# A quantised product folded into the attention stages on both sides of it, and input loads in two groups

## The chip, the cores and the metric

One core of a Trainium2 chip runs the whole network. The metric is the device time of one execution in microseconds (us). Engines: TensorE (PE; PEld is its weight load), VectorE (DVE), ScalarE (ACT), GpSimd (POOL) and SyncE (SP), which issues most DMAs.

## The reference

Four layers, each a cross attention and a feed-forward part, with a residual addition after each. x is 32 x 128 x 128 (batch, token, channel), the context 32 x 77 x 128, all float32.

```python
x = x + L0_xattn(layernorm(x), ctx, ctx)          # 16 heads
x = x + L0_ffn(layernorm(x))                      # causal self-attention, then 8 dense experts
x = x + L1_xattn(layernorm(x), ctx, ctx)          # relu on q, k, v and the output
x = x + L1_ffn(layernorm(x))                      # 16 routed experts with a capacity, top 2
x = x + L2_xattn(layernorm(x), ctx, ctx)
x = x + L2_ffn(layernorm(x))                      # quantised product, below
x = x + L3_xattn(layernorm(x), ctx, ctx, side)    # 8 heads, probabilities kept by a top-32 mask
x = x + L3_ffn(layernorm(x))                      # product with W plus a low-rank adapter

def L2_ffn(x, weight_int8, weight_scale, bias):
    x_scale = max(abs(x).max() / 127.0, 1e-5)     # one scale over ALL of x
    x_int8 = clip(round(x / x_scale), -128, 127)
    return (x_int8 @ weight_int8.T) * x_scale * weight_scale.T + bias
```

What matters here: the scale of the quantised product needs the maximum over all normalised rows, so no code can be made before the last quad of the third cross attention (`L2x`) has been summed and normalised.

## The kernel before

x stays in SBUF for the whole run, tokens on the partitions. The batch of 32 is worked on in eight quads of four. The program is a list of stages, `PHASES = ["L0x", "L0s", "L0m", "L1x", "L1a", "L1b", "L2x", "L2n", "L2f", "L3"]`: cross attention 0, self-attention and experts of layer 0, cross attention 1, routing (`L1a`) and experts (`L1b`) of layer 1, cross attention 2, norm and quantised product of layer 2, and the masked attention with the final product. Every engine has its own instruction list, written out by hand and walked in order; engines wait for each other with semaphores (`Signal`, counted per quad). Each stage starts on every engine when the last quad of the one before has been summed (`phase_start`, L505).

Start: SP issues all input loads in a row (L358 to L405), and TensorE and VectorE wait for the whole lot (`loaded`, L1475 and L1967). TensorE then transposes the context (L1973), ScalarE copies it (L917), and a chain of three small products between TensorE and VectorE (L1976 to L1496) makes the adapter's weight. VectorE's first statistics (L970) follow.

Cross attention (`tiled_body` on VectorE and ScalarE, `tiled` on TensorE, `tiled_stage` on GpSimd): a body per quad with four steps u. In each step TensorE makes the scores of the next (batch, head group) (L1763), VectorE takes their maxima in two halves (L1100) and packs them (L1109, L1111), TensorE transposes the maxima and makes the transposed scores (L1782, L1785), ScalarE takes the exponential (L827), TensorE sums the values (L1799) and VectorE divides (L1116, L1120). Beside it GpSimd normalises the quad after next (L515, L518, L564, L566). In `L2x` GpSimd also gathers the routed experts' rows into `picked` (L557), which VectorE adds to x before the statistics (`combine`, L1397). The bodies of most quads stand in a loop; VectorE's holds two bodies and runs twice.

`L2n` (L1565 to L1570): per quad VectorE's statistics (L970, L976), rstd on GpSimd, the normalised rows into `r` (L982) and their absolute maximum into `amax`. `L2f`: the maximum over partitions and the scale through two small matmuls (L1518 to L1527), then per quad three VectorE steps to codes (L1573 to L1578), a bf16 transposition on TensorE (L2032), ScalarE's copy (L962), the product (L2036), its scaling (L1580), the bias (L1583) and the sum into x (L1585). Each quad waits for the one before.

`L3` (`masked_stage` on all engines): bodies as in the cross attention, over ten values of g; body g holds attention of quad g, the values and norms of g-1, the final product of g-2, and the statistics and norm of g+2.

Of the kernel before, what the change touches and what calls it, by code (L numbers as in the profile page):

```python
# [19 lines left out]
I8 = mybir.dt.int8  # L20
I32 = mybir.dt.int32
ALU = mybir.AluOpType
# [13 lines left out]
DVE_SETUP = 27  # L36
# [7 lines left out]
PHASES = ["L0x", "L0s", "L0m", "L1x", "L1a", "L1b", "L2x", "L2n", "L2f", "L3"]  # L44
# [45 lines left out]
def program(nc, a, out):  # L90
    ctx = ExitStack()
    with ctx:
# [99 lines left out]
        picked = r[:, 0:16, :].rearrange("t b c -> t (b c)").rearrange("t (i n c) -> t i n c", i=2, c=D)  # L192

        lora = arena3[:, 0:310]
        t4 = arena3[0:4, 320:320 + D]
        t50 = arena3[0:50, 448:448 + D]
# [55 lines left out]

        loaded = ctx.enter_context(nc.semaphore("loaded"))
        ctx_loaded = ctx.enter_context(nc.semaphore("ctx_loaded"))
# [21 lines left out]
        ln = LayerNorm("", L0x=1, L0s=2, L0m=1, L1x=1, L1a=1, L2x=1, L2n=1, L3=1)  # L276
# [3 lines left out]
        tr_ps = signal("tr_ps", **every(1, L0m=1, L1a=1, L2f=1))  # L280
        nT_done = signal("nT_done", L0x=1, L0s=1, L1x=1, L2x=1, L0m=1, L1a=1, L2f=1)
# [28 lines left out]
        o_ps = signal("o_ps", L0x=1, L0s=1, L1x=1, L2x=1, L2f=1, L3=1)  # L310
        ctok_loaded = ctx.enter_context(nc.semaphore("ctok_loaded"))
        lin_done = signal("lin_done", L0x=1, L1a=1, L1x=1, L2x=1, L2f=3)
# [31 lines left out]
        normed_q = signal("normed_q", L2f=2)  # L344
# [11 lines left out]
        def _(sp):  # L356
            def load(dst, src):
# [4 lines left out]
            sp.dma_start(arena1[0:SC, 0:B * D].rearrange("k (b c) -> k b c", b=B),  # L362
                         a["ctx"].rearrange("b k c -> k b c")).then_inc(ctx_loaded, 16)
            load(ident[:], a["ident"])
            load(ones[:], a["ones"])
            load(before[:], a["before"])
            load(small[:, 0:16], a["headsel"])
            load(lin[:, 0, :], a["causal"][0])
            load(lin[:, 1, :], a["causal"][1])
            load(small[:, 16:24], a["headsel3"])  # L370
            load(xn[:, 0:2, :], a["lower"].rearrange("p (u c) -> p u c", u=2))
            load(x[:], a["x"].rearrange("b t c -> t b c"))
            for l in range(3):
# [4 lines left out]
                if l < 2:  # L378
                    load(bvo[:, l, 0, :], a[f"bv{l}"].partition_broadcast(128))
                    load(bvo[:, l, 1, :], a[f"bo{l}"].partition_broadcast(128))  # L380
            load(wself[:, 0:3, :], a["c_attn"].rearrange("c (i d) -> c i d", i=3))
            load(wself[:, 3, :], a["c_proj"])
            load(lnw[:, 0:1], a["ln1"].rearrange("(c o) -> c o", o=1))
            load(lnw[:, 1:2], a["ln2"].rearrange("(c o) -> c o", o=1))
# [3 lines left out]
            load(w1, a["w1"])  # L388
            load(w2, a["w2"].rearrange("(k f) c -> f k c", f=128))
# [10 lines left out]
            load(lora[0:50, 182:310], a["up_auxT"])  # L400
            early[0] = N_LOADS[0]
# [109 lines left out]
        def _(pool):  # L511
# [90 lines left out]

            def tiled_stage(p):
# [24 lines left out]
                body(0, 0)  # L628
                with pool.Fori(0, 2) as i:
# [5 lines left out]
            def masked_stage():  # L635
# [12 lines left out]

                def add_beta(g):
                    if g is not None:  # L650
                        wait_apart(pool, ln_att.normed.at(p, g, 0), pool_passed)
# [10 lines left out]
                def body(g, par):  # L662
                    if there(g - 2):
                        norm_out(g - 2)
# [1414 lines left out]
```

## Time and profile before

| | us |
|---|---|
| timed runs, median of three | 2119.8 |
| lowest and highest | 2101.3 and 2120.2 |
| the profiled execution | 2095.9 |
| its span, first to last instruction | 2093.9 |

| engine | busy, us | share of the span |
|---|---|---|
| PE | 1631.4 | 78% |
| DVE | 1287.4 | 61% |
| ACT | 748.1 | 36% |
| POOL | 505.6 | 24% |

The shares are means over ten stages with different limits, so they don't say what a change in one stage is worth; the windows and the timeline at the stages' ends do. The mean granted clock of TensorE in this execution is 0.855 of full speed.

### The profile page before, as it was taken

What the parts mean: (1) busy time and instruction counts of PE and PEld (TensorE: products, weight loads), DVE (VectorE), ACT (ScalarE), POOL (GpSimd) and SP (SyncE); (2) the same over time, 40 slices, a digit from 0 to 9 for tenths busy, and PEclk for the clock granted to TensorE, in tenths of its full rate; (3) what the DMA queues carried; (4) which work ended last, traced back from release to release, by engine and by line L of the source; (5) the groups of instructions that cost most, each with busy time, mean ns of one, the idle gap of its engine ahead of it and who ended that gap; (6) DMA issues with size and microseconds to landing.
All of it is one profiled execution on the core that took longest, in us unless ns stands there. A gap on an engine that the chain in (4) does not pass through costs nothing.

```text
span 2093.9 us, 59887 instructions
## 1 busy us (share of the span) xinstructions
PE 1631.4 (78%) x22633; PEld 1136.3 (54%) x22633; DVE 1287.4 (61%) x5731; ACT 748.1 (36%) x1177; POOL 505.6 (24%) x677
## 2 busy tenths in 40 slices
PE   1789867999898989969889656599268893169995
PEld 0466643555455666646666434477146662047774
DVE  1355545878777998965455555399346665546564
ACT  0244422323233666644334212143133341035442
POOL 0211112212101323223121244300454311023343
PEclk9998977999999999979889766699578896579997
DMA  7100000000000000010000000154110000000000
GB/s 215 47 3 2 3 2 1 15 9 8 9 14 16 20 19 19 19 35 2 3 3 3 11 24 21 40 154 123 50 30 15 8 3 1 0 2 8 13 12 17
DMA packets 65960, 52.37 MB, mean 25 GB/s; under 512 B 6587, under 2 KB 58203, under 8 KB 65555
## 3 DMA queue, kind: packets, MB, share of 16 engines
q1 hardware_dynamic: 61587, 41.66, 7.2%
q0 software_dynamic: 4096, 6.86, 1.1%
q8 instruction: 193, 3.16, 0.6%
q14 instruction: 84, 0.69, 0.1%
HBM read 33.26 MB, written 16.78 MB: 24 GB/s over the span
## 4 chain that ended last, share of the span: by engine, by line
PE 65%; DVE 14%; issue 11%; ACT 5%; POOL 2%; SPq 2%; DVEq 1%; DMA 0%; ACTq 0%; POOLq 0%
PE ps L1799 11%; PE ps L1763 9%; PE ps L1782 7%; PE ps L1940 3%; PE ps L1667 3%; DVE arena L1373 3%; PE ps L1858 3%; ACT arena L742 3%; PE ps L1870 3%; PE ps L1684 2%; PE ps L1592 2%; PE ps L1750 2%; PE ps L1734 2%; PE ps L1965 2%; SPq L358 2%
## 5 line engine op out<-in xcount | busy, mean ns | idle before, releaser
L1100 DVE TENSOR_REDUCE nm<-ps 128x8 f32<-128x616 f32 (+1 forms) x256 | 231.1, 903 | 289.3 <-PE ps L1763 283.4
L827 ACT ACTIVATE pt<-ps 77x2048 f32<-77x2048 f32 (+1 forms) x128 | 240.0, 1875 | 272.9 <-PE ps L1785 272.9
L1763 PE MATMUL ps<-arena 32*128 32x308 f32 (+1 forms) x1024 | 245.6, 559 | 41.1 <-DVE nm L1100 21.7
L1782 PE MATMUL ps<-arena 32*77 32x128 f32 (+1 forms) x4096 | 203.2, 317 | 16.9 <-ACT mT L749 16.9
L1373 DVE MATCH_REPLACE8 arena<-top,arena 128x77 f32<-128x77 f32 x1024 | 214.8, 223 | 0.3
L1782 PEld LDWEIGHTS ps<-arena 32*77 32x77 f32 (+1 forms) x4096 | 146.5, 175 | 67.4 <-ACT mT L749 32.4
L1375 DVE MAX8 top<-arena 128x8 f32<-128x77 f32 x1024 | 156.3, 223 | 0.4
L1116 DVE RECIPROCAL rcd<-ps 128x128 f32<-128x128 f32 x128 | 122.3, 955 | 55.4 <-PE ps L1799 53.0
L515 POOL TENSOR_SCALAR veps<-mv 128x4 f32<-128x4 f32 x72 | 13.9, 193 | 572.4 <-DVE mv L976 571.6
L1799 PE MATMUL ps<-pt,arena 77*32 77x128 f32 (+1 forms) x4096 | 142.7, 281 | 6.9 <-DVE arena L1120 6.9
L1799 PEld LDWEIGHTS ps<-pt,arena 77*32 77x32 f32 (+1 forms) x4096 | 107.0, 112 | 73.5 <-issue 72.5
L1799 PE MATMUL ps<-pt,onesx 77*32 77x128 f32 (+1 forms) x4096 | 141.6, 281 | 0.0
L1763 PEld LDWEIGHTS ps<-arena 32*128 32x128 f32 x1024 | 87.0, 207 | 100.4 <-issue 93.6
L1870 PEld LDWEIGHTS ps<-arena 128*128 128x128 f32 x1024 | 124.8, 193 | 28.1 <-issue 28.1
L1785 PE MATMUL ps<-mT,rsel 32*77 32x128 bf16 (+1 forms) x2048 | 129.0, 232 | 0.0
L1870 PE MATMUL ps<-arena 128*128 128x128 f32 x1024 | 125.2, 276 | 0.0
L1592 PE MATMUL ps<-ident,xn 128*128 128x128 f32 x208 | 41.9, 335 | 101.9 <-issue 74.2
L749 ACT ACTIVATE mT<-ps 128x128 bf16<-128x128 bf16 x128 | 35.8, 280 | 238.7 <-PE ps L1771 238.4
L1799 PEld LDWEIGHTS ps<-pt,onesx 77*32 77x32 f32 (+1 forms) x4096 | 119.3, 113 | 0.7
L791 ACT ACTIVATE pt<-ps 77x1024 f32<-77x1024 f32 x64 | 65.3, 1020 | 106.5 <-PE ps L1669 106.5
L600 POOL COPY arena<-arena 77x128 f32<-77x128 f32 (+1 forms) x96 | 23.9, 289 | 298.2 <-PE ps L1799 165.5
L1592 PEld LDWEIGHTS ps<-ident,xn 128*128 128x128 f32 x208 | 27.5, 167 | 118.1 <-issue 106.3
(262 smaller groups left out, 3140.9 us busy)
## 6 DMA issues: line engine op xcount, KB each, us to landing
arena<-aw_in SPq DMA_DIRECT2D x32, 308.0 KB, 2.9
to_experts<-zrow SPq DMA_DIRECT2D x1, 5120.0 KB, 20.4
arena<-to_experts SPq DMA_DIRECT2D x16, 320.0 KB, 3.2
of_experts<-arena SPq DMA_DIRECT2D x16, 320.0 KB, 2.7
arena<-ctx_in SPq DMA_DIRECT2D x2, 1232.0 KB
x_out<-x SPq DMA_DIRECT2D x8, 256.0 KB, 2.3
arena<-w_gate_in SPq DMA_DIRECT2D x16, 88.0 KB, 2.2
arena<-w_up_in SPq DMA_DIRECT2D x16, 88.0 KB, 2.1
```

The source lines that it names most:

```text
L791: act.activation(to[:, u % 2, :], ps[0:SC, bank:bank + 2, :].rearrange("k b n -> k (b n)"), ACT.Exp).then_inc(done.sem, 1)
L827: act.activation(pt2[0:keys, u % 2, :], ps[0:keys, 0:GROUPS, :].rearrange("k b n -> k (b n)"), ACT.Exp, scale=8.0 ** -0.5).then_inc(exp_do ...
L1100: dve.tensor_reduce(nm[:, u, half * 2 * PER:(half + 1) * 2 * PER].rearrange("q (b h) -> q b h", b=2), ps[:, GROUPS:GROUPS + 2, 0:PER * key ...
L1116: dve.reciprocal(rcd[:], bankB[:, S:2 * S]).then_inc(rc_done.sem, 1)
L1373: last = dve.match_replace(dst[:, i, :], top8[:, i, :], src[:, i, :], SEEN)
L1375: last = dve.max(top8[:, i, :], src[:, i, :])
L1592: last = pe.transpose(dst[:, u * 128:(u + 1) * 128], src[:, u, :], ident[:])
L1763: last = pe.matmul(ps[:, GROUPS + b, 0:PER * keys], qt[par][rows(j), u * S:(u + 1) * S], of_keys(par)[rows(j), u].rearrange("c i k -> c (i ...
L1782: pe.matmul(ps[0:keys, j, i * S:(i + 1) * S], of_keys(par)[rows(j), u, i, :], qt[par][rows(j), u * S:(u + 1) * S], start=not own, stop=False)
L1785: last = pe.matmul(ps[0:keys, j, i * S:(i + 1) * S], rsel[rows(j), i:i + 1].to_broadcast([ROWS, keys]), mT[rows(j), u % 2, :], start=False ...
L1799: last = pe.matmul(bankB[rows(j), part * S:(part + 1) * S], onesx[0:keys, i, :] if part else vx[par][0:keys, u, h, :], pt2[0:keys, u % 2, ...
L1870: last = pe.matmul(psT[1][:, e % 2, u * D:(u + 1) * D], hT[:, e % 2, k, u * S:(u + 1) * S], w2[:, 2 * e + k, :], start=k == 0, stop=k == 1)
```

## The change

The stages `L2n` and `L2f` are gone from the list. Their work goes to two places:

- Into `L2x`: in body g VectorE takes the statistics of quad g-1 after its sum (`stats_fed`) and the maximum of quad g-2 (`abs_max`), and GpSimd normalises quad g-2 in two passes into `r` (`norm_fed`) ahead of its gather. `picked` moves out of `r` into another buffer and is cleared by GpSimd when `L2x` starts, no longer by VectorE in `L1a`. GpSimd's bodies of `L2x` are written out instead of looped.
- Into `L3`: after the scale, the codes and the product of quads 0 and 1 come ahead of the stage, and body g makes those of quad g+2 (`codes`, `codes_t`, `fed`, `times`). GpSimd adds the bias (`add_bias2`). Two buffers (`vx3`) that VectorE cleared are now cleared by GpSimd.

VectorE's bodies in all four `TILED` stages loop over quads 2 and 3, then 4 and 5 (before: 1 and 2, then 3 and 4).

The loads come in groups: eleven first ones (eight issued by ScalarE) with the context, the rest of x, and all others; each has its own semaphore. What the first stage doesn't need is set up later: small tables in `L0s` (`late_setup`), the adapter's weight in `L1a` (`lora_weight`).

```diff
-PHASES = ["L0x", "L0s", "L0m", "L1x", "L1a", "L1b", "L2x", "L2n", "L2f", "L3"]
+PHASES = ["L0x", "L0s", "L0m", "L1x", "L1a", "L1b", "L2x", "L3"]
...
+            load_first(ident[:], a["ident"])
+            sp.dma_start(ctok.rearrange("k (b c) -> k b c", b=B), a["ctx"].rearrange("b k c -> k b c")).then_inc(ctx_loaded, 16)
+            load_first(small[:, 0:16], a["headsel"])
+            load_first(x[:, 0:2 * U, :], a["x"][0:2 * U].rearrange("b t c -> t b c"))
+            sp.dma_start(x[:, 2 * U:, :], a["x"][2 * U:].rearrange("b t c -> t b c")).then_inc(x_loaded, 16)
...
+            for i, w in enumerate("qkvo"):
+                act.dma_start(wx[0][:, i, :], a[f"W{w}0"]).then_inc(loaded_first, 16)
...
+            sp.wait_ge(setup_pe, QUADS)
+            load(w1, a["w1"])
+            load(w2, a["w2"].rearrange("(k f) c -> f k c", f=128))
...
                 def body(g, par):
                     last = isinstance(g, int)
+                    if picks and not (last and g < 2):
+                        norm_fed(g - 2)
                     if picks and not (last and g + 3 >= QUADS):
                         gather(g + 3, 1 - par)
...
+                    pool.memset(picked, 0.0).then_inc(picked_zeroed, 1)
                     tiled_stage(p)
...
+                add_bias2(0)
+                add_bias2(1)
+                for i in (0, 1):
+                    last = pool.memset(vx3[i], 0.0)
+                last.then_inc(vx_zeroed, 1)
...
+                        if p == "L2x" and u == 2 and not (isinstance(g, int) and g < 2):
+                            abs_max(g - 2)
+                        if p == "L2x" and u == 3 and behind:
+                            stats_fed(g - 1)
...
                 body(0, 0, True, False)
+                body(1, 1, True, True)
                 with dve.Fori(0, 2) as i:
-                    body(2 * i + 1, 1, True, True)
                     body(2 * i + 2, 0, True, True)
-                body(5, 1, True, True)
+                    body(2 * i + 3, 1, True, True)
                 body(6, 0, True, True, False)
...
+                def codes(g):
+                    dve.wait_ge(*scaled8.at(p, g, 0))
+                    dve.wait_ge(*x8_done.at(p, g, 0))
+                    dve.tensor_scalar(clipped, rows(r, g), xinv[:], 127.0, ALU.mult, ALU.min).then_inc(scaled8.sem, 1)
+                    dve.wait_ge(*scaled8.at(p, g, 1))
+                    dve.tensor_scalar(clipped, clipped, -128.0, MAGIC, ALU.max, ALU.add).then_inc(scaled8.sem, 1)
+                    dve.wait_ge(*scaled8.at(p, g, 2))
+                    dve.wait_ge(*x8_ps.at(p, g, 0))
+                    dve.tensor_scalar(xq, clipped, MAGIC, None, ALU.subtract).then_inc(x8_done.sem, 1)
...
+                        if u == 0 and there(g + 2):
+                            codes_t(g + 2)
+                        if u == 1 and there(g + 1):
+                            queries_t(g + 1)
                         if u == 3 and there(g - 2):
                             output(g - 2)
                         if there(g):
                             scores_t(g, par, u, 0)
                             scores_t(g, par, u, 2)
-                        if u == 0 and there(g + 1):
-                            queries_t(g + 1)
+                        if u == 0 and there(g + 2):
+                            fed(g + 2, bankA)
```

How the instructions stand now, at three places.

First, the DMAs that SP issues at the program's start; the names are the tiles above, `arena<-ctx_in` is the context. Before:

```order
L362 DMA arena<-ctx_in 77x32x128
L358 DMA ident<-ident_in 128x128
L358 DMA ones<-ones_in 128x128
L358 DMA before<-before_in 128x128
L358 DMA small<-headsel_in 128x16
L358 DMA lin<-causal_in 128x128 x2
L358 DMA small<-headsel_in 128x8
L358 DMA xn<-lower_in 128x256
L358 DMA x<-x_in 128x32x128
L358 DMA wx<-Wq_in 128x128
```

and now:

```order
L380 DMA ident<-ident_in 128x128
L383 DMA arena<-ctx_in 77x32x128
L380 DMA small<-headsel_in 128x16
L380 DMA x<-x_in 128x8x128
L386 DMA x<-x_in 128x24x128
L375 DMA arena<-causal_in 128x128 x2
L375 DMA wself<-c_attn_in 128x384
```

x came ninth and whole; it is now cut in two, and the first two quads come fourth. The weights of cross attention 0 have left SP's list for ScalarE's.

Second, VectorE from the last sum of `L2x` to the scale (`am` is the maximum over the quads, `amrow`, `xsc` and `xinv` the scale). Before:

```order
L1137 TENSOR_TENSOR x<-lin,x 128x512
L1565 UNCONDITIONAL_BRANCH
L1565 ISA
L970 ISA
L970 BN_STATS stats<-x 128x6
```

```order
L1570 TENSOR_REDUCE amax<-r 128x1
L1565 REGISTER_ALU
L1565 COMPARE_AND_BRANCH
L1518 TENSOR_REDUCE am<-amax 128x1
L1520 MEMSET arena 77x1024 x2
L1523 TENSOR_REDUCE amrow<-ps 1x1
L1524 TENSOR_SCALAR amrow<-amrow 1x1
L1526 COPY xsc<-ps 128x1
```

and now:

```order
L1229 TENSOR_TENSOR x<-lin,x 128x512
L1022 BN_STATS stats_fed<-x 128x6 x4
L1028 BN_AGGR mv_fed<-stats_fed 128x2 x4
L1237 TENSOR_REDUCE amax<-r 128x1 x2
L1635 TENSOR_REDUCE am<-amax 128x1
L1637 TENSOR_REDUCE amrow<-ps 1x1
L1638 TENSOR_SCALAR amrow<-amrow 1x1
L1640 COPY xsc<-ps 128x1
L1641 RECIPROCAL xinv<-xsc 128x1
L1642 MEMSET mpad 128x128
```

The loop over eight quads between the last sum and the scale is gone; one quad's statistics and two maxima stand there, and the two memsets have left.

Third, TensorE in a body of `L3` (`L1647` and `L1761` are the scores, `L1684` and `L1798` the values, `w8b` the quantised weight, `identb` the identity for a transposition). Before, at step 0:

```order
L1647 MATMUL ps<-arena 128x308 x2
L1654 MATMUL ps<-identb,mpad 128x128
L1684 MATMUL ps<-pt,arena 32x128 x8
L1684 MATMUL ps<-pt,onesx 32x128 x8
L1684 MATMUL ps<-pt,epsx 32x128 x8
L1667 MATMUL ps<-arena 77x128 x2
L1669 MATMUL ps<-mT,rsel 77x128 x2
```

and now, at step 0 and between steps 0 and 1:

```order
L1761 MATMUL ps<-arena 128x308 x2
L1768 MATMUL ps<-identb,mpad 128x128
L1798 MATMUL ps<-pt,arena 32x128 x8
L1798 MATMUL ps<-pt,onesx 32x128 x8
L1798 MATMUL ps<-pt,epsx 32x128 x8
L1716 MATMUL ps<-identb,arena 128x128 x4
L1781 MATMUL ps<-arena 77x128 x2
```

```order
L1783 MATMUL ps<-mT,rsel 77x128 x2
L1723 MATMUL ps<-w8b,arena 128x128 x4
L1761 MATMUL ps<-arena 128x308 x2
L1768 MATMUL ps<-identb,mpad 128x128
L1798 MATMUL ps<-pt,arena 32x128 x8
```

Four transpositions of codes stand behind the values, and four products behind the step's last scores.

## Rows read from the trace of the kernel before

**Rows 1.** Windows: start:end, length, busy us (instructions) of each engine, PEclk, DMA, GB/s.

```profile
1750.00:1800.00 50.00, 2.16 (x11) 1.26 (x11) 29.67 (x117) 0.60 (x1) 9.60 (x16) 0.50 0.00 0
...
1930.00:1950.00 20.00, 20.00 (x377) 16.04 (x369) 13.90 (x40) 9.43 (x15) 8.68 (x11) 1.00 0.01 4
```

**Rows 2.** Timeline of the start: start us, duration, engine, line, what [idle before <-releaser].

```profile
38.66 0.29 SPq L358 DMA_DIRECT2D arena<-up_auxT_in  x1
...
42.31 4.34 PE L1973 MATMUL ps<-ident,arena 77*128 77x77 f32 x32 [42.31 <-DMA arena<-up_auxT_in]
...
43.09 4.02 ACT L917 ACTIVATE ctxT<-ps 128x308 f32<-128x308 f32 x8 [41.06 <-PE ps L1973]
...
50.46 0.87 DVE L970 BATCH_NORM_STATS2 stats<-x 128x6 f32<-128x128 f32 x4 [0.17 <-DVE w3T L1496]
```

**Rows 3.** Windows of the start, while the context and while x is loaded.

```profile
6.00:8.00 2.00, 0.00 (x0) 0.00 (x0) 0.07 (x3) 0.00 (x0) 0.10 (x1) 1.00 0.95 230
...
16.00:18.00 2.00, 0.00 (x0) 0.00 (x0) 0.00 (x0) 0.00 (x0) 0.00 (x0) 1.00 1.06 291
```

**Rows 4.** Timeline from the last sum of L2x through the first quad of L2n.

```profile
1750.73 0.69 DVE L1137 TENSOR_TENSOR x<-lin,x 128x512 f32<-128x512 f32 x1
1751.87 0.88 DVE L970 BATCH_NORM_STATS2 stats<-x 128x6 f32 x4 [0.45 <-DVE x L1137]
1752.93 0.38 DVE L976 BATCH_NORM_AGGREGATE mv<-stats 128x2 f32<-128x6 f32 x4 [0.19 <-DVE stats L970]
...
1756.24 0.69 DVE L1570 TENSOR_REDUCE amax<-r  x1
```

**Rows 5.** Timeline of the scale, the first quad of L2f, and the start of L3.

```profile
1791.72 0.16 DVE L1518 TENSOR_REDUCE am<-amax 128x1 f32<-128x8 f32 x1
...
1792.16 0.91 DVE L1520 MEMSET arena<- 77x1024 f32 x1 [0.28 <-DVE am L1518]
...
1795.89 0.49 DVE L1573 TENSOR_SCALAR lin<-r,xinv 128x512 f32 x1 [0.33 <-DVE xinv L1527]
...
1801.14 0.69 DVE L1585 TENSOR_TENSOR x<-x,arena 128x512 f32 x1
...
1844.76 0.86 DVE L970 BATCH_NORM_STATS2 stats<-x 128x6 f32<-128x128 f32 x4
...
1852.04 1.40 PE L1647 MATMUL ps<-arena 64*128 64x308 f32 x4 [0.73 <-issue]
```

**Rows 6.** Timeline, start of L0s: second statistics behind rstd and two GpSimd passes.

```profile
302.88 0.87 DVE L970 BATCH_NORM_STATS2 stats<-r 128x6 f32<-128x128 f32 x4 [4.08 <-POOL r L566]
```

**Rows 7.** Timeline: start of L1a on VectorE, start of L2x on GpSimd and TensorE.

```profile
1170.20 1.76 DVE L1542 MEMSET r<- 128x2048 f32 x1 [0.49 <-DVE x L1135]
...
1467.42 0.19 POOL L554 COPY places<-places_all 128x8 int32<-128x8 int32 x1 [126.82 <-DMA of_experts<-arena]
...
1493.90 1.09 PE L1592 MATMUL ps<-ident,xn 128*128 128x128 f32 x4 [29.68 <-issue]
```

**Rows 8.** Timeline at loop jumps: VectorE before body 3 (L0s), TensorE before body 3 (L2x).

```profile
453.98 1.22 DVE L1100 TENSOR_REDUCE nm<-ps 128x8 f32<-128x1024 f32 x1 [2.89 <-issue]
...
1603.03 0.74 PE L1763 MATMUL ps<-arena 32*128 32x308 f32 x4
...
1608.83 1.40 PE L1763 MATMUL ps<-arena 32*128 32x308 f32 x4 [3.17 <-issue]
```

**Rows 9.** Waits (total us, times, longest), 1560 to 1740 in L2x, 1880 to 2040 in L3.

```profile
DVE nm L1100 <- PE ps L1763: 54.7, 29, 4.0
...
DVE nm L998 <- PE ps L1647: 45.1, 25, 7.0
```

**Rows 10.** Timeline inside L3: VectorE, GpSimd and TensorE.

```profile
1988.31 1.04 POOL L566 TENSOR_TENSOR xn<-xn,rstd 128x512 f32<-128x512 f32 x1 [0.18 <-POOL xn L564]
1988.32 1.05 DVE L1009 TENSOR_TENSOR mpad<-nm,mpad 128x8 bf16<-128x8 f32 x1
...
1990.51 0.64 PE L1662 MATMUL ps<-dropper,arena 128*77 128x128 bf16 x8
```

More of the change, by code:

```diff
@@ L628, in tiled_stage @@
                 body(0, 0)
+                if picks:
+                    for g in range(1, QUADS):
+                        body(g, g % 2)
+                    norm_fed(QUADS - 2)
+                    norm_fed(QUADS - 1)
+                    return
                 with pool.Fori(0, 2) as i:
@@ L1482, in _ @@
             setup(dve.tensor_tensor(rsel[:], tmod[:, 0:PER], tmod[:, PER:2 * PER], ALU.add))
-            for l in range(3):
-                setup(dve.tensor_scalar(bkm[:, l, :], gmask[:], bqk[l][:, 1:2], None, ALU.mult))
-            setup(dve.tensor_reduce(gmask3[:], small[:, 16:24].rearrange("c (j i) -> c i j", i=PER), AX.X, ALU.add))
-            setup(dve.tensor_scalar(dropper[:], ident[:], DROP, None, ALU.mult))
-            setup(dve.tensor_reduce(eseen[:], xn[:, 0:2, :].rearrange("p u (i j) -> p (u i) j", j=E1), AX.X, ALU.add))
@@ L1507, in _ @@
                 if p == "L3":
-                    dve.memset(mpad[:], 0.0).then_inc(am_step, 1)
-                if p == "L2f":
+                    dve.wait_ge(*amax_done.all("L2x", QUADS - 1))
                     n_am = [0]
@@ L1518, in _ @@
                     am(dve.tensor_reduce(am1[:], amax[:], AX.X, ALU.max))
-                    for i in (0, 1):
-                        last = dve.memset(vx3[i], 0.0)
-                    last.then_inc(vx_zeroed, 1)
                     dve.wait_ge(am_ps, 1)
@@ L1611, in room, with codes_t, fed @@
                     return ps[0:SC, bank + h // PER, h % PER * S:(h % PER + 1) * S]
+                def codes_t(g):
+                    pe.wait_ge(*x8_done.at(p, g, 1))
+                    pe.wait_ge(*x8T_done.at(p, g, 0))
+                    if not isinstance(g, int) or g > 4:
+                        pe.wait_ge(*quad_done.at(p, g, -4))
+                    if not isinstance(g, int) or g > 3:
+                        pe.wait_ge(*att_done.at(p, g, -3))
+                    if not isinstance(g, int) or g > 1:
+                        pe.wait_ge(*qf_done.at(p, g, -1))
+                    for u in range(U):
+                        last = pe.transpose(bankAb[:, u * S:(u + 1) * S], xq[:, u, :], identb[:])
+                    last.then_inc(x8_ps.sem, 1)
+                def fed(g, bank):
+                    pe.wait_ge(*x8T_done.at(p, g, 1))
+                    pe.wait_ge(*y8_done.at(p, g, 0))
+                    for u in range(U):
+                        last = pe.matmul(bank[:, u * D:(u + 1) * D], xqT[:, u, :], w8b[:], start=True, stop=True)
+                    last.then_inc(y8_ps.sem, 1)
                 def queries_t(g):
                     pe.wait_ge(*ln.normed.at(p, g, 1))
+                    pe.wait_ge(*y8_done.at(p, g + 1, 1) if there(g + 1) else y8_done.all(p, QUADS - 1))
                     if not isinstance(g, int) or g > 3:
@@ L2026, in _ @@
                     continue
-                with pe.Fori(0, QUADS) as g:
-                    if p == "L2f":
-                        pe.wait_ge(*normed_q.at(p, g, 1))
-                        pe.wait_ge(*quad_done.at(p, g, 0))
-                        for u in range(U):
-                            last = pe.transpose(bankAb[:, u * S:(u + 1) * S], xq[:, u, :], identb[:])
-                        last.then_inc(tr_ps.sem, 1)
-                        pe.wait_ge(*nT_done.at(p, g, 1))
-                        for u in range(U):
-                            last = pe.matmul(bankB[:, u * D:(u + 1) * D], xqT[:, u, :], w8b[:], start=True, stop=True)
-                        last.then_inc(o_ps.sem, 1)
 def kernel(**inputs):
```

262 lines of the change are left out of this document (162 added, 100 removed).

## The prediction, made before the changed kernel ran

> **What bounds the kernel now.** I read the windows first, then the timeline at every seam, then the waits inside the two attention stages. The kernel is a chain of ten stages, and two stretches hold nearly no matmul work. In the fifty microseconds after 1750 TensorE is busy for 2.16 us at a granted clock of 0.50 [rows 1]: these are the two stages that the change takes out. And at the start nothing is computed until the last of the input loads has been issued at 38.66 us; the first matmul runs at 42.31, the last copy of the transposed context ends at 43.09 + 4.02 = 47.11, and the first statistics start at 50.46 [rows 2]. Between them the attention stages are bound by TensorE: in the last one it is busy for 20.00 of 20 us at full clock, and VectorE for 13.90 [rows 1].
>
> **The base.** The span is 2093.9 us and its execution took 2095.9 us; I sum against 2095.9. The three timed runs are 2101.3, 2119.8 and 2120.2, so their median is 23.9 above the profile. I put the forecast half way between, 11 above the sum.
>
> **Start.** ScalarE and SP issue eleven loads and the context before anything else. Their bytes are 64 KB (identity), 1232 (context), 8, 512 (two quads of x), 4 x 64 (weights) and 2 x 64 (biases): 2.2 MB. The context's stretch moves 230 GB/s, that of x 291 [rows 3]. At 230 GB/s that is 9.6 us, after about 2 us until data flow and about 2 until the last has landed: 14 us. From landing to the first statistics the old start needs 47.11 - 42.2 = 4.9 us (transposes, then copies); the product for the adapter weight that followed (47.11 to 50.46) moves away [rows 2]. So the first statistics start at about 19, a gain of 31. The row's bounds are 291 GB/s and no tail (landing at 10, first statistics at 15, gain 35) and the other 1.5 MB of x ahead of the weights (6.5 us more, gain 25). ScalarE issues no DMA in this trace; its eight issues, even at twice SP's 0.29 us [rows 2], fit into the 14. The Trainium skill (DMA: Bandwidth & Descriptors, Issuing engines are not separate DMA queues) says that DMAs of several engines run on the same sixteen engines and interleave, and save issue time alone; by it the weights take part of the context's bandwidth, which my sum of all bytes already charges.
>
> The postponed setup on VectorE (nine short instructions) falls in the first quad of the self-attention, where VectorE waits 4.08 us for GpSimd anyway [rows 6]: nothing, and about 2 us if that cover went. The adapter's three products go into the routing stage beside a wait for GpSimd; the clearing of `picked`, 1.76 us on VectorE, leaves the same place [rows 7]. That wait is some 1.7 (4.08 less two passes of 1.04 [rows 10] and their gaps). The old chain of 3.35 us less 1.7 leaves 1.6 at most, against 1.76 removed: I take -1, between 0 and -1.8.
>
> **Clearing on GpSimd.** `picked` (128x2048) is now cleared by GpSimd right before the first gather of the third cross attention. GpSimd starts there at 1467.42 after a DMA and TensorE waits 29.68 us for what follows [rows 7], so all of it is on the path. No large memset of GpSimd is in the trace: below by VectorE's 1.76 us, above by GpSimd's own 1.04 us for 512 columns of two inputs [rows 10], four times: 4.2. A memset reads nothing, so I take 2.5, nearer to the memset's row.
>
> **Norm and maximum in the third cross attention.** Each of eight quads gets four BN_STATS and BN_AGGR (1751.87 to 1752.93 + 0.38, so 1.4 us) and a maximum (0.69) on VectorE [rows 4], and two elementwise passes with their rstd on GpSimd. VectorE waits 54.7 us for scores in 29 of the instructions between 1560 and 1740 [rows 9], some 1.9 us each, so 2.1 us a quad fits in principle. But the statistics are the last thing in a body, just where the next scores come. I take 2 us for the stage; 0 if all hides, 12 if each quad pays 1.5. GpSimd's 4 us come ahead of the gather, and behind the gather the next quad's norm waits; the list of waits of that stretch holds none of VectorE's on a gather, so there is room.
>
> **VectorE's loop.** Bodies 1 and 2, 3 and 4 were looped; now 2 and 3, 4 and 5, in all four cross- and self-attentions. TensorE jumps back before bodies 3 and 5 and waits 3.17 us there; VectorE's own jump cost 2.89 us beside it [rows 8]. Now VectorE's comes alone, before body 4. Where scores wait on VectorE, some 1.3 us of 2.9 remain: 5 us over four stages, between 0 (hidden in its waits) and 12 (all exposed).
>
> **The seam.** Before: the last sum ends at 1750.73 + 0.69 = 1751.42, and the first masked scores run at 1852.04: 100.6 us [rows 4, 5]. After, in series: statistics 1.4; rstd and two passes on GpSimd 4.1 [rows 6]; the last maximum 0.7; the scale, 1791.72 to 1795.89 = 4.2 less 1.4 (two memsets of 0.91 go to GpSimd, and 0.4 of waiting for TensorE comes out from under them) = 2.8 [rows 4, 5]; codes, transposition, product and addition of quad 0, from 1795.89 to 1801.14 + 0.69 = 5.9 less the bias addition (0.7 and a gap) = 5.1; then, as before, statistics to scores, 1844.76 to 1852.04 = 7.3 [rows 5]. With 0.5 for two seams that is 21.9, a gain of 78.7. GpSimd's work there, two bias passes and two memsets, may hold VectorE up. A subtraction of VectorE over 128x8 took 1.05 us, more than its additions over 128x512 (0.69), and ended when the GpSimd pass beside it ended (1988.31 + 1.04) [rows 5, 10]. I charge 1.5 (0 to 4): 77.
>
> The Trainium skill (SBUF — State Buffer, Who interferes with whom) says that VectorE and GpSimd share one port pair as a lock, held for a whole instruction, taken by copies and tensor_scalar in their fast modes and by two-input operations against GpSimd's reads. The rows agree. By it, not by 1.5, each of the three code steps would wait for a whole GpSimd instruction; that case is the third rival.
>
> **In the masked stage.** Six quads get four transposes and four products in bf16 on TensorE. Eight bf16 matmuls of that width take 0.64 us [rows 10], so 0.6 a quad, 3.6 in all, and up to 10 if waits for VectorE or ScalarE come with them. VectorE gets 2.8 us a quad of code and scale steps; it waits 45.1 us for scores in 25 places of 160 us [rows 9], 7 us a quad, and the new steps stand where it waits. ScalarE's extra copy and GpSimd's bias pass stay off the path.
>
> **Sum.** -31 - 1 + 2.5 + 2 + 5 - 77 + 3.6 = -95.9, hence 2000.0 against the profiled execution, and 2011 half way to the median.
>
> **Rivals.** First, the early loads don't arrive early: ScalarE's small loads stand behind the rest of x and what SP issues next. Nearly all loads landed only at 42 before, and a late set at 30 us costs 16 more: 2027. For it speaks that nothing in the trace shows ScalarE's issue; against it that SP's order alone brings context and x first.
>
> Second, the added steps at VectorE's body seams and its lone jump stop TensorE in the attentions. The worst ends above, 12 and 12 instead of 2 and 5, with 6 for the slower clock after such stops, add 23: 2034. For it: the half maximum before the next scores is the tightest wait of a body. Against it: 1.9 us of idle time per instruction.
>
> Third, the lock: 1 us for each of three code steps and the scaling in the prologue, and 1 us a quad for six quads, add about 9: 2020. For it the 1.05 us row; against it, VectorE has the time in the loop.
>
> Fourth, the other side: the waits make TensorE lose its clock in the masked loop. After the stop of 3.17 us at 1608.83 the same scores matmuls take 1.40 us instead of 0.74 [rows 8], the lower of its two levels (1.2 of 2.4 GHz). If one stop a body did that through the 190 us of the loop, two thirds of it would be added, about +125: 2136, no change; from a part of the cross attention on it would be slower. It decides only if such stops come in nearly every body; the trace has them at the jumps alone.
>
> **Chances.** Forecast 0.64; late loads 0.12; seams 0.11; lock 0.07; clock 0.06, half of it within 1%. The bounds of the terms reach from -110 to -61 on the profile's base, 1986 to 2035; with the runs' offset the likeliest stays in 1990 to 2030, and the range over the rivals is 1984 to 2038. Faster by over 1% (about what a measurement of this kernel can tell from no change) 0.94, within 1% 0.03, slower 0.03.
>
> **What will show it.** The first statistics at 19 (15 to 25) us; the third cross attention longer by no more than 10 us from the first gather to its last sum; 22 to 26 us from that sum to the first masked scores; VectorE idle 3 us alone before body 4; the masked loop full at clock 1.00. I am wrong if the first statistics come after 30, if TensorE stops in every body, or if the scale waits long for GpSimd's last norm.

## The result and the profile after

| us | before | after |
|---|---|---|
| timed runs, median | 2110.6 (four runs) | 2018.6 (four runs) |
| lowest and highest | 2086.2 and 2120.2 | 2008.0 and 2047.4 |
| the profiled execution | 2095.9 | 2008.0 |
| its span | 2093.9 | 2006.2 |

The changed kernel takes 0.960 of the time of before, with a 95% interval from 0.953 to 0.966. This ratio leaves out executions in a slower state, such as the one of 2047.4 us (granted clock 0.846, against 0.859 to 0.864 in the other three), so it is not the quotient of the two medians. The forecast was 2011 us, between 1984 and 2038, and 2000.0 against the profiled execution; the median is 2018.6, and the profiled execution took 2008.0. So the total was near, and the terms behind it have to be read one by one. The page of the changed kernel, its first line and the busy times:

```profile
span 2006.2 us, 59690 instructions
...
PE 1636.4 (82%) x22633; PEld 1141.6 (57%) x22633; DVE 1281.2 (64%) x5688; ACT 747.4 (37%) x1177; POOL 535.8 (27%) x704
```

Nothing was computed faster: TensorE is busy for 5 us longer than before and the span is 87.7 us shorter. What went is time in which TensorE had no work. I cut both traces at the same instructions (the first statistics, each stage's last sum, GpSimd's first instruction and TensorE's first matmul of `L2x`, the first masked scores); changes are taken before rounding:

| stretch, us | before | after | change | forecast |
|---|---|---|---|---|
| up to the first statistics | 50.5 | 18.7 | -31.8 | -31 |
| `L0x` | 246.7 | 253.8 | +7.1 | +5 over all four attention stages |
| `L0s` | 350.3 | 358.0 | +7.7 | its part of the 5 |
| `L0m` | 271.4 | 270.6 | -0.8 | 0 |
| `L1x` | 250.9 | 245.4 | -5.4 | its part of the 5 |
| `L1a` | 162.2 | 160.4 | -1.8 | -1 |
| `L1b` | 135.5 | 134.3 | -1.2 | 0 |
| GpSimd's start of `L2x` to the first matmul | 26.5 | 28.4 | +2.0 | +2.5 |
| `L2x`, first matmul to last sum | 257.5 | 268.6 | +11.1 | +2, and its part of the 5 |
| seam, last sum to first masked scores | 100.6 | 22.3 | -78.4 | -77 |
| `L3`, from there to the end | 241.9 | 245.7 | +3.9 | +3.6 |

The start and the seam give 110 us (108 forecast). The rest of the kernel gives 22 of it back, where 12 was forecast. The start, in the timeline (ACTq and SPq are the sequencers that issue DMAs):

```profile
1.67 4.54 SPq L380 DMA_DIRECT2D small<-headsel_in  x1
...
4.27 0.45 ACTq L971 DMA_DIRECT2D bvo<-bo_in  x1
...
13.77 4.34 PE L2094 MATMUL ps<-ident,arena 77*128 77x77 f32 x32 [13.77 <-DMA x<-x_in]
...
14.56 4.02 ACT L974 ACTIVATE ctxT<-ps 128x308 f32<-128x308 f32 x8 [8.52 <-PE ps L2094]
...
18.71 0.88 DVE L1022 BATCH_NORM_STATS2 stats<-x 128x6 f32<-128x128 f32 x4 [4.11 <-ACT ctxT L974]
```

The first loads have landed at 13.77 (estimated at 14 from their bytes), and 4.9 us later the statistics start [rows 2]. The seam, in the timeline:

```profile
1737.55 0.69 DVE L1229 TENSOR_TENSOR x<-lin,x 128x512 f32<-128x512 f32 x1
...
1738.43 0.87 DVE L1022 BATCH_NORM_STATS2 stats_fed<-x 128x6 f32<-128x128 f32 x4 [0.18 <-DVE x L1229]
...
1742.76 1.04 POOL L586 TENSOR_TENSOR r<-r,rstd_fed 128x512 f32<-128x512 f32 x1 [0.18 <-POOL r L584]
...
1743.94 0.69 DVE L1237 TENSOR_REDUCE amax<-r 128x1 f32<-128x512 f32 x1 [3.52 <-POOL r L586]
...
1747.39 0.91 DVE L1106 TENSOR_SCALAR arena<-r,xinv 128x512 f32<-128x512 f32 x1
...
1749.53 0.48 DVE L1106 TENSOR_SCALAR arena<-r,xinv 128x512 f32<-128x512 f32 x1
...
1752.33 0.69 DVE L1124 TENSOR_TENSOR x<-x,lin 128x512 f32<-128x512 f32 x1
...
1760.50 1.40 PE L1761 MATMUL ps<-arena 64*128 64x308 f32 x4 [0.73 <-issue]
```

From 1738.24 to 1760.50 it goes in the series that was summed: statistics, GpSimd's norm, the last maximum, the scale, codes, the product, the statistics of `L3`. The windows show the same two stretches as [rows 1]: the seam, in which TensorE has little to do, now lasts 22 us instead of 100, and the masked loop is nearly full.

```profile
1738.00:1761.00 23.00, 4.80 (x25) 3.29 (x27) 12.40 (x43) 3.67 (x7) 13.13 (x17) 0.50 0.00 0
1836.00:1856.00 20.00, 19.62 (x371) 15.90 (x367) 16.78 (x39) 10.14 (x16) 7.81 (x10) 1.00 0.06 16
```

In `L2x` the timeline shows GpSimd's clearing, and in a later body what VectorE's new statistics do at its end:

```profile
1441.22 1.80 POOL L738 MEMSET arena<- 128x2048 f32 x1 [125.31 <-DMA of_experts<-arena]
...
1681.98 0.87 DVE L1022 BATCH_NORM_STATS2 stats_fed<-x 128x6 f32 x4
...
1683.04 0.38 DVE L1028 BATCH_NORM_AGGREGATE mv_fed<-stats_fed 128x2 f32<-128x6 f32 x4 [0.19 <-DVE stats_fed L1022]
...
1683.39 0.80 DVE L1192 TENSOR_REDUCE nm<-ps 128x8 f32<-128x616 f32 x1
...
1684.25 0.79 PE L1884 MATMUL ps<-arena 32*128 32x308 f32 x4 [0.87 <-DVE nm L1192]
```

The half maximum that frees the score bank runs behind the statistics, and TensorE waits for it. From the sum of quad 0 on, the list of waits of `L2x` has this wait (total us, times, longest); over the same stretch of the kernel before no such line stands:

```profile
PEld ps L1884 <- DVE nm L1192: 5.3, 6, 1.5
...
PE ps L1884 <- DVE nm L1192: 4.0, 5, 1.3
```

The waits are not all of the 11 us: the mean granted clock between the sums of quads 0 and 7 is 0.86, where it was 0.89 before.

In `L0s` the jump of VectorE's loop, which stood before body 3 beside TensorE's [rows 8], is now alone before body 4. TensorE waits for it in full:

```profile
473.84 1.22 DVE L1192 TENSOR_REDUCE nm<-ps 128x8 f32<-128x1024 f32 x1 [2.66 <-issue]
...
475.12 1.03 PE L1881 MATMUL ps<-causal,identb 128*128 128x512 bf16 x2 [3.08 <-DVE nm L1192]
```

### The profile page after: what moved, and what is told of

Same layout as the page of the kernel before. It is cut to its first block and busy times, and to the rows that moved or that the text cites. A ratio compares the mean times of both kernels' runs of the same rounds, so it can differ in the third digit from the quotient of the medians.

```text
span 2006.2 us, 59690 instructions
## 1 busy us (share of the span) xinstructions
PE 1636.4 (82%) x22633; PEld 1141.6 (57%) x22633; DVE 1281.2 (64%) x5688; ACT 747.4 (37%) x1177; POOL 535.8 (27%) x704
## 5 line engine op out<-in xcount | busy, mean ns | idle before, releaser
L1903 PEld LDWEIGHTS ps<-arena 32*77 32x77 f32 (+1 forms) x4096 | 148.3, 177 | 68.7 <-issue 33.5
L620 POOL COPY arena<-arena 77x128 f32<-77x128 f32 (+1 forms) x96 | 23.9, 289 | 302.4 <-PE ps L1920 167.5
L1685 PEld LDWEIGHTS ps<-ident,xn 128*128 128x128 f32 x208 | 27.6, 167 | 112.3 <-issue 95.4
## 6 DMA issues: line engine op xcount, KB each, us to landing
x_out<-x SPq DMA_DIRECT2D x8, 256.0 KB, 2.4
```

Of the source, the lines that this page charges most:

```text
L1685: last = pe.transpose(dst[:, u * 128:(u + 1) * 128], src[:, u, :], ident[:])
L1903: pe.matmul(ps[0:keys, j, i * S:(i + 1) * S], of_keys(par)[rows(j), u, i, :], qt[par][rows(j), u * S:(u + 1) * S], start=not own, stop=False)
```

## The experiments

Spans and stretches are those of the profiled executions; medians are of the timed runs.

**Statistics later in the third cross attention.** Step 1 of the next body is a place where VectorE waits for scores; the statistics go there, ahead of the second half maximum, and GpSimd normalises behind its gather.

```diff
+                        if p == "L2x" and u == 1 and not (isinstance(g, int) and g < 2):
+                            stats_fed(g - 2)
...
-                        if p == "L2x" and u == 3 and behind:
-                            stats_fed(g - 1)
+                        if p == "L2x" and u == 3 and isinstance(g, int) and g == QUADS - 1:
+                            stats_fed(g - 1)
...
-                    if picks and not (last and g < 2):
-                        norm_fed(g - 2)
                     if picks and not (last and g + 3 >= QUADS):
                         gather(g + 3, 1 - par)
+                    if picks and not (last and g < 2):
+                        norm_fed(g - 2)
```

> VectorE's added statistics in the third cross attention move from the end of a body, ahead of the next quad's first half maximum, to step 1 of the next body, where VectorE waited 1.65 us for scores; GpSimd gathers before it normalises. If the place is what costs, the stage (first matmul to last sum, 268.6 us in the changed kernel, 257.5 before) comes to 258 to 262, TensorE's waits for the maxima (4.0 us in 5 places, 5.3 in the weight loads) go, and the whole gets 7 to 10 us shorter. If the amount of added work costs, or GpSimd's passes beside VectorE, the stage stays within 2 us of 268.6.

Measured: the stage takes 257.2 us (257.5 before the change), the span is 1999.4, the median 2002.5. Its list of waits keeps 0.8 us for the half maxima, and the statistics stand where VectorE waits for scores anyway:

```profile
PEld ps L1886 <- DVE nm L1192: 0.8, 3, 0.3
```

```profile
1659.24 0.87 DVE L1022 BATCH_NORM_STATS2 stats_fed<-x 128x6 f32 x4 [0.38 <-DVE x L1511]
1660.29 0.38 DVE L1028 BATCH_NORM_AGGREGATE mv_fed<-stats_fed 128x2 f32<-128x6 f32 x4 [0.18 <-DVE stats_fed L1022]
1662.30 0.80 DVE L1192 TENSOR_REDUCE nm<-ps 128x8 f32<-128x616 f32 x1 [1.63 <-PE ps L1886]
```

The same work, 2.1 us a quad on VectorE and 4 on GpSimd, costs 11 us in one order and nothing in another. The order was the cost, not the amount, and by the waits it was the statistics' place on VectorE; GpSimd's new order came with it in this run and was not tried alone.

**Less added work in that stage.** The kernel leaves out the statistics, the norm and the maximum of quads 0 to 5.

```diff
-                    if picks and not (last and g < 2):
-                        norm_fed(g - 2)
...
-                        if p == "L2x" and u == 2 and not (isinstance(g, int) and g < 2):
-                            abs_max(g - 2)
-                        if p == "L2x" and u == 3 and behind:
+                        if p == "L2x" and u == 3 and isinstance(g, int) and g == QUADS - 1:
                             stats_fed(g - 1)
...
```

> Leaves out the statistics, the norm and the maximum of quads 0 to 5 in the third cross attention (their codes are then made from rows that aren't normalised; the scale from two quads). It gives the whole price of the added work there. If the added work is the 11 us, the stage comes to 257 to 260 us. If VectorE's lone loop jump and the clock are the larger part, it stays at 263 or more.

Measured: 258.7 us for the stage. But 86.9 of them lie ahead of the sum of quad 0, against 83.0 in the run before this one, as the granted clock fell once more there, for some 10 us. From the sum of quad 0 to that of quad 7 the stage takes 171.8 us; with the work at its later place it takes 174.1, before the change 174.5, in the changed kernel 185.7. So at the later place all but some 2 us of the work is hidden. VectorE's lone jump is in this kernel too: without the statistics ahead of it, the interval between the sums of quads 2 and 3 is 24.9 us (25.8 before, 30.9 in the changed kernel). So the jump alone costs nothing there.

**VectorE's bodies written out**, in all four stages.

```diff
-                with dve.Fori(0, 2) as i:
+                for i in (0, 1):
                     body(2 * i + 2, 0, True, True)
                     body(2 * i + 3, 1, True, True)
```

> VectorE's two looped bodies are written out in all four stages, so its jump before body 4 is gone; TensorE's loops stay. If the lone jump is what lengthened the self-attention, its interval from the sum of quad 2 to that of quad 3 falls from 44.5 to 37 us (36.95 before the change), and the three cross attentions change by 0.5 us each: 8 to 10 us in all. If a clock drop that comes by chance did it, the interval stays above 42 while no jump stands there.

Measured: that interval of `L0s` is 36.8 us (37.0 before, 44.5 in the changed kernel), and in `L2x` 27.7 instead of 30.9; in the other two cross attentions it moves by 0.3 and 0.1. The span is 1989.4, the median 2002.8. So the lone jump cost 7.6 us in `L0s`, 3.3 in `L2x` beside the statistics, and hardly anything elsewhere. The jump itself differs: in `L0s`, whose loop holds 446 instructions of VectorE, VectorE stands still for 2.66 us, and in the three cross attentions (154 to 237 instructions) for 0.4 to 0.7. In that interval of `L2x` the statistics alone add some 2 us (27.7 against 25.8 before). With the short jump right behind them it is 5, as TensorE then waits longer and its granted clock falls to 0.50 (1625 to 1631 us):

```profile
1622.19 0.80 DVE L1192 TENSOR_REDUCE nm<-ps 128x8 f32<-128x616 f32 x1 [0.38 <-issue]
...
1623.05 0.79 PE L1884 MATMUL ps<-arena 32*128 32x308 f32 x4 [1.26 <-DVE nm L1192]
```

`L0x` got 13 us shorter, which the jump doesn't explain; the clock behind TensorE's own jumps does, as the next run shows.

**TensorE's bodies written out too.**

```diff
-                over_parities(pe, body)
+                for g in range(QUADS):
+                    body(g, g % 2, g < QUADS - 1, g > 0)
```

> As the kernel before it, and TensorE's looped bodies in the four stages are written out too. If the jumps are what stop TensorE at eight places (3.1 to 3.4 us each) and the stops are what lower its clock behind them (17, 17, 7, 6, 17, 7, 17 and 7 us at half clock in the changed kernel), 26 us of stops and up to 47 us of lost clock go: 50 to 73 us shorter than the changed kernel, and a median near 1950. If instructions of code written out have to be fetched as slowly, or the clock falls for another reason, it is within 15 us of the changed kernel.

Measured: a span of 1944.4 and a median of 1948.1, 0.927 (0.923 to 0.931) of the kernel before. No stop of issue above 1.5 us is left in the four stages. `L1x` takes 229.7 us (245.4), `L0s` 338.5 (358.0). What such a stop costs beyond its 3.1 us is read from windows of 4 us behind the second jump in `L0x`, first in the changed kernel (stop up to 186.10), then in the kernel before (stop up to 216.61; the clock is the third number from the end):

```profile
188.00:192.00 4.00, 3.84 (x60) 2.93 (x64) 1.66 (x10) 1.41 (x2) 1.20 (x2) 0.50 0.00 0
192.00:196.00 4.00, 4.00 (x68) 3.40 (x60) 1.56 (x4) 0.57 (x1) 0.00 (x0) 0.50 0.01 4
196.00:200.00 4.00, 4.00 (x15) 1.34 (x18) 1.48 (x3) 0.98 (x3) 2.08 (x2) 0.50 0.00 0
```

```profile
218.00:222.00 4.00, 3.56 (x54) 2.70 (x53) 1.96 (x9) 1.07 (x2) 1.20 (x2) 0.50 0.00 0
222.00:226.00 4.00, 4.00 (x77) 2.74 (x75) 2.88 (x6) 1.95 (x3) 0.96 (x1) 0.98 0.01 4
```

TensorE falls to the lower of its two levels (1.2 of 2.4 GHz) in both, and gets back after some 17 us in the first and 7 in the second, with the same instructions. In executions whose `L0x` and `L1x` have the same code (the changed kernel, the two experiments above that touch only `L2x`, and three below) `L1x` takes 245.4, 251.0, 245.6, 245.3, 251.1 or 251.2 us: two values, 5.6 apart. So the -5.4 of `L1x` in the table is this, and not the change. Of the +7.1 of `L0x` 5.9 lie in one interval with such a stop (36.4 us between two sums, 30.5 before). But `L0x` takes 251.3 to 253.8 us in these six executions and 246.7 in the one before the change, so whether the change has a part in it stays open.

**The loads issued by SP alone**, the eight of ScalarE right behind the first quads of x.

```diff
-            for i, w in enumerate("qkvo"):
-                act.dma_start(wx[0][:, i, :], a[f"W{w}0"]).then_inc(loaded_first, 16)
+            for i, w in enumerate("qkvo"):
+                sp.dma_start(wx[0][:, i, :], a[f"W{w}0"]).then_inc(loaded_first, 16)
...
```

> SP issues the eight loads that ScalarE issued, right behind the first quads of x; all else as in the changed kernel. There ScalarE's eight issues took 0.74 to 4.72 us, beside SP's third, which alone took 4.54. If who issues matters little, since x lands last anyway, the first statistics stay at 18.7 to 20 us. If ScalarE's own list is what brought the weights in early, they are issued 3.6 us behind x and the first statistics come at 22 to 26.

Measured: the first statistics at 19.50, 0.8 us later. Now the last bias lands last:

```profile
14.57 4.34 PE L2094 MATMUL ps<-ident,arena 77*128 77x77 f32 x32 [14.57 <-DMA bvo<-bo_in]
...
19.50 0.87 DVE L1022 BATCH_NORM_STATS2 stats<-x 128x6 f32<-128x128 f32 x4 [4.12 <-ACT ctxT L974]
```

The Trainium skill (DMA: Bandwidth & Descriptors, Issuing engines are not separate DMA queues) says that DMAs issued by several engines save issue time alone. The trace agrees: SP issues the eight loads until 11.75 us, ScalarE had issued them by 4.72, and the start comes 0.8 us later. What brings the start forward is mainly which loads are waited for, as the next run shows.

**Waiting for the other loads too at the start**, all but the two weights of the dense experts.

```diff
             pe.wait_ge(loaded_first, 16 * FIRST_LOADS)
+            pe.wait_ge(loaded, 16 * (early[0] - 2))
...
             dve.wait_ge(loaded_first, 16 * FIRST_LOADS)
+            dve.wait_ge(loaded, 16 * (early[0] - 2))
```

> TensorE and VectorE wait at the start for all loads but the two weights of the dense experts; the order of the loads stays as changed. The last load waited for is issued at 31.82 + 0.29 us. If not waiting for the rest is the main part of the start's gain, the first statistics come at 38 to 40 instead of 18.7 and the span is longer by the same 20 us; the other 11 of the 31.75 us are then the order and what was postponed. If the early start were lost again later in the first stage, the span would be longer by less than 10.

Measured: the first statistics at 40.50, 21.8 us later; so 21.8 of the 31.8 come from the groups and 10 from the new order and what was postponed. The span is longer by 40.5, though, where some 20 was expected. 17 us of the excess lie in `L2x`, whose code is the same: in its first body the clock fell again and stayed low for 34 us of nearly full work, where it was up in the changed kernel. Why it fell in this execution no run shows. The windows of 10 us, this run's and the changed kernel's, in the first body of the stage in both:

```profile
1551.00:1561.00 10.00, 10.00 (x128) 7.31 (x127) 3.40 (x8) 1.92 (x2) 2.06 (x7) 0.50 0.01 2
```

```profile
1521.00:1531.00 10.00, 10.00 (x250) 7.77 (x250) 6.20 (x15) 4.02 (x3) 3.83 (x7) 1.00 0.01 3
```

**Both improvements together**: the first and the fourth experiment's edits.

> VectorE's added statistics at their new place in the third cross attention, and the bodies of VectorE and TensorE in the four stages written out. If the two gains lie in different places they add: the third cross attention from 256.0 (written out alone) to 244 to 249, the whole 7 to 11 us below the written-out kernel's 1944.4 us of span. If the statistics hide only behind TensorE's stops, it stays within 3 us of 1944.

Measured: the stage takes 242.5 us instead of 256.0, the span is 1926.3, the median 1940.3. In the stage the gains add, by 13.5 us where 7 to 12 was expected. Of the 18.1 us of span 7.6 lie in `L0x`, whose code is the same; the medians differ by 7.8.

**All loops written out.** On top of that, the loops of the dense experts, the routing and the masked stage, and GpSimd's in the attentions, in the same way.

```diff
-            with e.Fori(0, QUADS // 2 - 1) as i:
-                body(2 * i + 1, 1, True, True)
-                body(2 * i + 2, 0, True, True)
+            for g in range(QUADS):
+                body(g, g % 2, g < QUADS - 1, g > 0)
...
```

> As the kernel before it, with the loops of the dense experts, the routing and the masked stage written out as well on all compute engines. TensorE's stop of 2.54 us in the masked stage and VectorE's two of 2.76 and 3.06 in the dense experts go, with some 3 us of lower clock behind each: 10 to 18 us shorter than the kernel before it. If the code then has to be fetched too slowly, new stops of issue appear and it isn't shorter.

Measured: `L0m` 257.9 us (273.8), `L1a` 155.3 (160.4), `L3` 240.0 (246.0), the median 1911.2, 0.905 (0.897 to 0.912) of the kernel before. This version beats both kernels. The three stages save 27 us and the median 29, where 10 to 18 was expected. The span, 1915.1, is only 11.2 us shorter, as `L0x` takes 10.6 more in this execution.

**The kernel before, written out**, as in the fourth experiment.

> The kernel before, with the bodies of VectorE and TensorE in the four stages written out: it gives the change's price with no jump in either kernel (against the changed kernel written out, span 1944.4, and with the statistics later, 1926.3). If the change's terms stand by themselves, the start is 31 us later, the seam 100.6 instead of 22.3, the third cross attention 242 to 246 (as with the statistics later, 242.5; 256.0 with them at the body's end): a span of 2022 to 2040, 85 to 95 above 1944.4. If the eight stops hid the added work in the kernel before's place (VectorE's jump lay beside TensorE's), the span is above 2050, since then the change's gain without jumps is larger than measured.

Measured: a span of 2041.8 and a median of 2032.5. Against the changed kernel written out alike the medians differ by 84.4, and by 92.2 with the statistics later (the kernel before gave 2106.9 beside this run, 2105.1 and 2112.6 beside those two). The seam is 100.6 there too. The third cross attention takes 250.5 us, above the 242 to 246 expected; 90.9 of them lie ahead of the sum of quad 0, against 83.2 in the changed kernel written out. From there to the sum of quad 7 the price of the statistics at a body's end is seen without jumps: 159.6 us here, 172.8 in the changed kernel written out, and 159.3 with the statistics later. Some 3 of these 13 us may be the clock's: they lie in one interval (30.1 us, 28.0 and 27.6 beside it), in which 18 us have a granted clock of 0.62.

**GpSimd's beta pass twice** in the masked stage. What called for it are rows of the changed kernel's timeline that I had not forecast (the first and last rows are sums of two quads, 25.77 us apart):

```profile
1895.23 0.69 DVE L1101 TENSOR_TENSOR x<-ps,x 128x512 f32 x1
...
1895.77 0.73 POOL L695 COPY arena<-arena 77x256 f32 x2
...
1895.84 3.42 DVE L1106 TENSOR_SCALAR arena<-r,xinv 128x512 f32 x1
...
1896.47 1.28 POOL L688 TENSOR_TENSOR r<-x,gb 128x512 f32 x1
...
1897.71 1.26 POOL L684 TENSOR_TENSOR x<-x,wsc 128x512 f32 x1
...
1921.00 0.69 DVE L1101 TENSOR_TENSOR x<-ps,x 128x512 f32 x1
```

The step that takes 0.48 us alone takes 3.42 beside four GpSimd instructions in a row, two copies and two passes.

```diff
+                    pool.tensor_tensor(rows(r, g), rows(x, g), ..., ALU.add).then_inc(beta_first.sem, 1)
+                    wait_apart(pool, beta_first.at(p, g, 1), pool_passed)
                     pool.tensor_tensor(rows(r, g), rows(x, g), ..., ALU.add).then_inc(beta_done.sem, 1)
```

> GpSimd adds beta twice in each body of the masked stage (the second pass writes the same values, behind a semaphore on the first). In the changed kernel VectorE's first code step in five of those bodies takes 3.0 to 3.4 us instead of 0.47, and ends where GpSimd's copies and its two passes end. If these passes hold the step and VectorE has room for it, the step changes by up to 1.3 us (longer, or shorter where it gets in between the two passes), and the interval between sums in the masked stage stays at 25.8 us: then the 0.76 us a quad that the stage has grown by is TensorE's eight bf16 matmuls (0.40 + 0.40). If the held step is on the path, the interval grows to 26.5 to 27 and the stage from 245.7 to 250 or more.

Measured: the step slips into the gap of 0.19 us between the two passes and takes 2.19 us; the next one is then held beside the second pass. The stage takes 245.6 us, as in the changed kernel (245.7). But the three steps of this quad became only 0.7 us longer together (5.1 against 4.3), and after them TensorE waits 0.48 us for the codes; this interval between sums grows from 25.8 to 26.3. So VectorE had little room left here.

```profile
1899.34 2.19 DVE L1109 TENSOR_SCALAR arena<-r,xinv 128x512 f32 x1
...
1899.98 1.27 POOL L689 TENSOR_TENSOR r<-x,gb 128x512 f32 x1
...
1901.44 1.27 POOL L691 TENSOR_TENSOR r<-x,gb 128x512 f32 x1 [0.19 <-POOL r L689]
...
1901.57 1.42 DVE L1111 TENSOR_SCALAR arena<-arena 128x512 f32<-128x512 f32 x1
```

## Why the prediction came out as it did

- **Start, -31: right** (-31.8, landing at 13.77 for 14). The first rival, ScalarE's loads late, is out: they were issued by 4.72 us, and who issues is worth 0.8.
- **Seam, -77: right** (-78.4). Of the 1.5 charged for GpSimd's port 0.6 was seen: the first three code steps took 0.91, 0.55 and 0.50 beside the memsets and copies, against 0.48, 0.43 and 0.43 for the next quad.
- **Masked stage, +3.6: the size came out** (+3.9), the cause in part. A quad grew from 25.02 to 25.77 us, and the eight bf16 matmuls take 0.40 + 0.40 at full clock. VectorE's waits for scores, 45.1 us in 160 [rows 9], fell to 20.3 in 13 places: that is where its new steps went. But the forecast had them wholly hidden, and the changed kernel's TensorE waited for the codes of two quads:

```profile
1765.67 0.61 PE L1716 MATMUL ps<-identb,arena 128*128 128x128 bf16 x4 [1.03 <-DVE arena L1111]
...
1813.69 3.32 DVE L1108 TENSOR_SCALAR arena<-arena 128x512 f32<-128x512 f32 x1
...
1817.89 0.40 PE L1716 MATMUL ps<-identb,arena 128*128 128x128 bf16 x4 [0.88 <-DVE arena L1111]
```

The second wait stands behind a code step that took 3.32 us instead of 0.43 beside GpSimd's copies and passes. So the third rival, the lock, is real, longer than charged, and on the path at this one place. In the other execution of the old stage, in the kernel before written out, it takes 238.3 us and not 241.9, most of it in the interval with TensorE's jump (30.3 us, not 33.5); against that one the change is +7.4. So the good fit of the size is partly luck.

- **Clearing on GpSimd, +2.5:** +2.0; the memset took 1.80, close to VectorE's 1.76 [rows 7].
- **`L1a`, -1:** -1.8, the end of its range; its new code took 159.6 to 162.5 us in nine executions, so this is within their scatter.
- **Third cross attention, +2: wrong.** This is the step that failed: "the statistics are the last thing in a body, just where the next scores come. I take 2 us for the stage; 0 if all hides, 12 if each quad pays 1.5". They didn't hide: 11 us together with the jump, 13 without any jump (some 3 of them perhaps the clock's). The sign that was named, no more than 10 us from the first gather to the last sum, failed with them. I had read the cover as 54.7 us of waits in 29 places, some 1.9 each, and taken a mean where the one place counted. That place had no wait in the kernel before, while at step 1 of the next body VectorE waited 1.2 to 3.8 us for scores.
- **VectorE's lone jump, +5 over four stages: its sum was in range, its distribution was wrong.** I gave each stage the same 1.3, from a jump of 2.89 us that is one of `L0s` [rows 8]; in the cross attentions the jump takes 0.4 to 0.7. The intervals say 7.6 in `L0s`, where TensorE waited for all of it and its clock fell behind, 3.3 in `L2x`, 0.3 and 0.1 in the other two: 11 in all, near the upper bound of 12.
- So the second rival, the seams of the bodies, came true in its mechanism and in half of its size: `L2x`, `L0s` and the two small jumps give 19 us where the forecast had 7 and the rival 30 (12, 12 and 6 for the clock). That is 12 more than forecast, and the total is 8 off. The differences in `L0x` and `L1x` nearly cancel (+6.8 and -5.5 without the jumps; the clock's, with what stays open in `L0x`), and `L0m`, `L1a`, `L1b`, the seam, the start and the clearing each came out 0.5 to 1.4 below. That the total fits better than its largest error is luck. (Half of the 23.9 us between median and profile is 12, not 11; that changes nothing here.)
- **Fourth rival, the clock in the masked loop:** it didn't come; the window there stands at 1.00. The price of a stop was read too low all the same: I took the 3.17 us and what was visible behind one jump, while TensorE's eight jumps in the four stages and VectorE's four beside them cost some 62 us in the changed kernel (spans of 2006.2 less 1944.4; between the medians it is 70).

## What to carry to other kernels

Work that is moved under another engine's time is hidden only if the place in the order has a wait of its own: read the wait at that very instruction, not the mean over the stage, and if it is short, look for the step a few microseconds away that waits longer. Two small delays at one place can cost more than their sum: here a loop's jump of 0.4 us was free alone, a few statistics cost some 2 us alone, and the two together 5, as the clock fell behind them. And a cost read from a row of one stage is not that of another: the same jump took 2.66 us where the loop was longer. Before a change of a few microseconds is judged by one trace, look at how the clock came back behind each stop of TensorE, as the same code differs by 6 us a stage from that alone.

## What was not expected of the hardware

- A loop's jump costs TensorE 2.5 to 3.6 us in the four stages and the masked one, and VectorE 2.7 to 3.1 us in `L0s` and the dense experts (446 and 643 instructions of VectorE in the loop), but only 0.4 to 0.7 in the cross attentions. Behind a stop of TensorE's jump its clock stays at half for 7 or 17 us while it is busy nearly all the time (3.84, 4.00 and 4.00 of 4 us in the three windows of the longer case). Written out, the four stages have no such stop.
- VectorE's code step was held for four GpSimd instructions in a row (3.42 us for 0.48), and with a gap of 0.19 us ahead of the last pass it was let in there (2.19 us). The Trainium skill (SBUF — State Buffer, Who interferes with whom) describes the shared port pair as locked for a whole instruction; here the lock went from one GpSimd instruction to the next, as long as they followed each other without a gap.
- SP's third issue, 8 KB behind the context, took 4.54 us, while ScalarE issued eight loads beside it in 0.42 to 0.59 each.
